# A decoder layer on one core: the squares of k, q and the gated sum move from GpSimd to ScalarE

### What does this kernel compute?

```python
def l2norm(x):                       # used on q and k
    return x * jax.lax.rsqrt(jnp.sum(x * x, -1, keepdims=True) + 1e-06)

q = short_conv_silu(hidden_states @ Wq, conv_q_w)      # k, v alike
...
o = wts[..., 0:1] * ms_out + wts[..., 1:2] * delta_out + wts[..., 2:3] * v_direct
o = o * jax.lax.rsqrt(jnp.mean(o * o, -1, keepdims=True) + 1e-05) * o_norm_w
```

### Which lines change?

ScalarE makes the squares with its Square function: those of k and q in new segments `k_sq` and `q_sq` right behind `k_act` and `q_act` (`v_sq` holds nothing), that of the gated sum in L's segment `gate`. GpSimd's stage F is gone, and so is its instruction in `gate`. ORDER has three more F segments, each right behind the F of an `_act`.

```diff
-    F=[name + part for name in "kvq" for part in ("", "_conv", "_act")],
+    F=[name + part for name in "kvq" for part in ("", "_conv", "_act", "_sq")],
...
-    "A2 R R B A2 B B A2 A2 R A2 A2 R R R A2 A2 B A2 B B R T2 A2 R F F B A2 B R B T2 R F A2 "
-    "B B T2 F F R A2 B R T2 R A2 B T2 T2 T2 B T2 T2 A2 T2 R F F F B B B L L A2 F L L L B L "
+    "A2 R R B A2 B B A2 A2 R A2 A2 R R R A2 A2 B A2 B B R T2 A2 R F F B A2 B R B T2 R F F "
+    "A2 B B T2 F F R A2 B R T2 R A2 B T2 T2 T2 B T2 T2 A2 T2 R F F F F B B B L L A2 F F L L "
...
                     act.activation(th[:, t % 2, :, :], y[:, :, :], ACT.Tanh).then_inc(sem["tanh"], 1)
+                    yield name + "_sq"
+                    if name != "v":
+                        act.wait_ge(sem["silu"], total("silu", i, n + 1))
+                        act.activation(sq[:, t, :, :], qk[:, t, :, :], ACT.Square)\
+                            .then_inc(sem["sq"], 1)
...
+                yield "gate"
+                act.wait_ge(sem["osum"], total("osum", i, 2))
+                act.activation(o2[:, :, :], o1[:, :, :], ACT.Square).then_inc(sem["osq"], 1)
                 yield "oT"
...
-            def stage_f(i):
-                for n, name, t in ((1, "k", 1), (3, "q", 0)):
-                    yield name + "_act"
-                    pool.wait_ge(sem["silu"], total("silu", i, n))
-                    pool.tensor_tensor(sq[:, t, :, :], qk[:, t, :, :], qk[:, t, :, :], ALU.mult)\
-                        .then_inc(sem["sq"], 1)
...
-                yield "gate"
-                pool.wait_ge(sem["osum"], total("osum", i, 2))
-                pool.tensor_tensor(o2[:, :, :], o1[:, :, :], o1[:, :, :], ALU.mult)\
-                    .then_inc(sem["osq"], 1)
```

More of the change, by code:

```diff
@@ L1959, in _ @@
                            zero[:, 0:NT * D]).then_inc(xe_zero, 16)
-            run(F=stage_f(0))
             pool.wait_ge(early_in, EARLY)
@@ L1969, in _ @@
                     ALU.mult).then_inc(sem["tapw"], 1)
-            run(F=stage_f(1), L=stage_l(0), A1=stage_a1(1))
+            run(L=stage_l(0), A1=stage_a1(1))
             pool.wait_ge(consts_in, CONSTS)
             pool.wait_ge(xe_zero, 16 * (ZERO_DMAS + 1))
-            run(B=stage_b(0), F=stage_f(2), L=stage_l(1),
+            run(B=stage_b(0), L=stage_l(1),
                 A1=stage_a1(2))
-            run(B=stage_b(1), R=stage_r(0), F=stage_f(3), L=stage_l(2),
+            run(B=stage_b(1), R=stage_r(0), L=stage_l(2),
                 A1=stage_a1(3))
             with pool.Fori(2, B - 2) as i:
-                run(B=stage_b(i), R=stage_r(i - 1), F=stage_f(i + 2),
-                    L=stage_l(i + 1), A1=stage_a1(i + 2))
+                run(B=stage_b(i), R=stage_r(i - 1), L=stage_l(i + 1), A1=stage_a1(i + 2))
             run(B=stage_b(B - 2), R=stage_r(B - 3), L=stage_l(B - 1))
```

### What did one profiled run look like?

How to read it: one execution, slowest core, us unless ns; L and a number is a source line. 1 busy time by engine, 2 the same in 40 slices (tenths; PEclk the granted TensorE clock), 3 DMA queues, 4 the chain that set the end, 5 groups by cost and what they waited for, 6 DMA issues and landing times.

```text
span 1408.6 us, 23518 instructions
## 1 busy us (share of the span) xinstructions
PE 1140.1 (81%) x8471; PEld 954.4 (68%) x8478; DVE 950.7 (67%) x2060; ACT 734.0 (52%) x961; POOL 395.2 (28%) x307
## 2 busy tenths in 40 slices
PE   5787889899799789879878979975342999999991
PEld 3676777677587677767667767643222899999991
DVE  5665865886987778789788787534142666666654
ACT  1323276676766856758666676565540333333330
POOL 4403203323512511711431351121121022222223
PEclk9899899999999999999999999986555999999996
DMA  8000173273363445237326235435812044444424
GB/s 340 31 1 1 29 171 78 58 160 82 94 144 69 109 108 121 72 93 161 83 51 155 68 95 123 109 88 143 253 28 73 5 110 110 110 108 109 110 28 134
DMA packets 46098, 141.35 MB, mean 100 GB/s; under 512 B 8893, under 2 KB 26278, under 8 KB 33449
## 3 DMA queue, kind: packets, MB, share of 16 engines
q1 hardware_dynamic: 36536, 122.26, 33.9%
q0 software_dynamic: 9456, 17.71, 5.8%
HBM read 117.26 MB, written 22.87 MB: 99 GB/s over the span
## 4 chain that ended last, share of the span: by engine, by line
PE 53%; DVE 21%; issue 9%; ACT 7%; DMA 6%; POOL 3%; SPq 1%; DVEq 0%; POOLq 0%; ACTq 0%
PE bank L607 48%; PE bank L610 4%; DMA nhat<-places 4%; DVE acc L1366 4%; DVE actx L1591 2%; DVE Ta L1379 1%; ACT nhat L1177 1%; DVE y L1325 1%; POOL XT L1856 1%; ACT nhat L1183 1%; DVE Tb L1379 1%; DMA msw<-in_msw 1%; DVE o L1471 1%; ACT gs L1060 1%; POOL XT L1859 1%
## 5 line engine op out<-in xcount | busy, mean ns | idle before, releaser
L1366 DVE SCALAR_TENSOR_TENSOR acc<-vpad,msw,acc 128x256 f32<-128x256 f32 x472 | 211.6, 510 | 3.5
L1177 ACT ACTIVATE nhat<-nhat,minus_place 120x2048 f32<-120x2048 f32 x80 | 159.8, 1997 | 27.3 <-DMA nhat<-places 27.3
L1183 ACT ACTIVATE nhat<-nhat 120x2048 f32<-120x2048 f32 x80 | 152.9, 1911 | 1.1
L1935 POOL DMA_INDIRECT y_rows<-ye,yrow_i x48 | 77.3, 1611 | 224.9 <-DVE ye L1740 216.8
L607 PE MATMUL bank<-w_part,hT_part 128*128 128x256 f32 x1152 | 140.1, 283 | 0.0
L607 PE MATMUL bank<-xeT_part,w_part 128*128 128x512 f32 (+1 forms) x768 | 137.8, 341 | 1.5 <-DVE xeT_part L1690 1.5
L607 PEld LDWEIGHTS bank<-w_part,hT_part 128*128 128x128 f32 x1152 | 138.7, 192 | 0.0
L607 PEld LDWEIGHTS bank<-xeT_part,w_part 128*128 128x128 f32 x768 | 120.1, 192 | 18.7 <-issue 1.9
L1060 ACT ACTIVATE W<-bank 128x512 f32<-128x512 f32 x144 | 83.6, 597 | 78.7 <-PE bank L607 72.6
L607 PE MATMUL bank<-nhat,tab 120*32 120x256 f32 x1280 | 94.4, 418 | 35.9 <-ACT gs L1060 30.5
L1885 POOL TENSOR_TENSOR prod<-gs,Qs 128x512 f32<-128x512 f32 x40 | 53.1, 1327 | 242.0 <-ACT gs L1060 241.6
(11 more groups left out here) (265 smaller groups left out, 2528.7 us busy)
## 6 DMA issues: line engine op xcount, KB each, us to landing
nhat<-places SPq DMA_DIRECT2D x80, 960.0 KB, 6.9
w<-in_w SPq DMA_DIRECT2D x16, 1024.0 KB, 10.0
expert_in<-gs POOLq DMA_DIRECT2D x6, 1056.0 KB, 13.0
xe<-expert_in SPq DMA_DIRECT2D x8, 792.0 KB, 6.1
xT<-in_xT SPq DMA_DIRECT2D x8, 256.0 KB, 2.9
o<-in_xT SPq DMA_DIRECT2D x8, 256.0 KB, 2.8
x_tok<-in_x_tok SPq DMA_DIRECT2D x8, 256.0 KB, 2.7
y_rows<-x SPq DMA_DIRECT2D x8, 256.0 KB, 2.7
```

The costliest lines, as they stand in the source:

```text
L1177: act.activation(nhat[b][:, :, :], nhat[b][:, :, :], ACT.Abs, bias=away[0:S2, 0:1]).then_inc(sem["near"], 1)
L1183: act.activation(nhat[NEAR[n]][:, :, :], nhat[NEAR[n]][:, :, :], ACT.Relu, scale=-1.0, bias=1.0).then_inc(sem["nhat"], 1)
L1366: ins = dve.scalar_tensor_tensor(dst, src, w, dst, ALU.mult, ALU.add)
L1935: pool.indirect_dma_start(out=y_dram, out_offset=bass.IndirectOffsetOnAxis(ap=yrow_i[j][:, t:t + 1], axis=0), in_=ye[j][:, t, :], in_offse ...
```

### What were the times without the change?

| what | value |
|---|---|
| median of three runs | 1401.82 us (1394.66 to 1410.77) |
| profiled execution | 1410.42 us, span 1408.6 us |
| TensorE matmul busy | 1140.1 us (81%) |
| VectorE busy | 950.7 us (67%) |
| ScalarE busy | 734.0 us (52%) |
| GpSimd busy | 395.2 us (28%) |
| chain that ended last | PE 53%, DVE 21%, issue 9%, ACT 7%, DMA 6%, POOL 3% |
| squares of k and q on GpSimd | 16, 16.8 us together |
| squares of the gated sum on GpSimd | 8, 9.8 us together |

### What did the forecast say?

TensorE was taken to bound the steady stretch, with waits crossing to in-order VectorE and ScalarE. Terms summed to 1.6 us for each of six batches, about 10 us, taken as 7 after absorption: 1409 us, range 1396 to 1422.

### Did it help?

Change in run time: +1.3%.

The changed kernel takes 1421.65 us (median of four runs, 1419.48 to 1428.49) where the kernel before takes 1402.59 us: a ratio of 1.0131 with a 95% interval of 1.0097 to 1.0166, 13.6 to 23.3 us slower. The profiled execution of the changed kernel took 1421.86 us; that of the kernel before, 1410.42 us, was one of its longest, so the two spans are only 11.4 us apart.

A forecast was written before the change was run, and what follows sets the result against it.

The forecast's parts named there:

- The removal from GpSimd: Sixteen squares of k and q, about 1.05 us each, and eight of the gated sum leave GpSimd; itself gives little.
- The wait at k: ScalarE waits 2.2 us for VectorE's product, squares 0.62; v's projection eviction moves 536.71 to about 539.5, VectorE held 1.4 us.
- At q nothing: Square of q on ScalarE: ScalarE was idle afterwards, so no cost.
- Some of it is absorbed: Of about 10 us over six full-pipeline batches, some vanishes in waits other engines would have had anyway, leaving 7 us.
- The gated sum, 0.2 us a batch: XT evictions 1.8 us later, VectorE's Tn about 1.0; against this Tn may fall from 1.53 to 0.69 us; net 0.2.
- The way to not slower: GpSimd's departure shortens Tn and more VectorE work beside it, TensorE's queued work fills the k wait; ends near 1396 us.

### Why was the prediction right about the direction and too small in size?

The forecast was a loss of 7 us, 1409 us; the kernel lost 19, 1421.65 us. That this lies in the range of 1396 to 1422 at all is luck: it is 0.35 us from its end, and one of the four executions took 1428.49 us. A loss of over 1%, which it became, had been given a chance of 0.27. The cause that the prediction named is the right one in kind: **squares whose inputs are not ready stand in ScalarE's list ahead of evictions that are, and wait and square together hold those back.** With all 24 squares still on ScalarE, but at places where their inputs were ready, and at the gated sum behind the evictions of XT and `gs`, the kernel took 1398.93 us, 0.9941 of the kernel before instead of 1.0131 of it. So it is not the squares' time on ScalarE as such, 24 times 0.63 us, that costs, but their places in its list. Nor is it the standing still alone: with only the waits at those places and the squares on GpSimd the kernel took 1409.46 us, 1.0033 of the kernel before, some 4.6 us.

What follows reads TensorE's lag: TensorE runs the same matmuls in both kernels, and the lag is how much later each starts in the changed one.

- **The removal from GpSimd gives little.** Right: GpSimd lost 27.1 us of work, and even where nothing was held back any more the kernel was only 0.3 to 0.9% faster than before.
- **The wait at k, 2.2 us plus 0.62, holds up the eviction of v's projection and so VectorE by 1.4 us a batch.** Both lengths were right: ScalarE waited 2.23 us and squared for 0.63, and VectorE stood still for 1.48 us. TensorE's lag rose by 1.57 us where the clock was full, and with the square of k alone put back on GpSimd that step was gone and the kernel took 1415.87 us, 1.0057 of the kernel before: k is worth about 10 us of the 19. But the step did not come over VectorE. In the lines below TensorE waits for `gT`, `cT` and `gs`, three other evictions that the square holds back: its lag rises by 0.81, 0.49 and 0.26 us behind them, 1.56 us in all in this batch. That the path named and the path taken cost nearly the same is luck.
- **At q nothing.** Right: the lag does not move there (0.01 us and less).
- **Some of it is absorbed, so 10 us become 7.** No row stood under this allowance. At k it failed: the lag stayed flat from there to the gated sum, and nothing of the 1.57 us was given back.
- **The gated sum, 0.2 us a batch.** This is the term that was mis-sized most. Putting the gated sum alone back on GpSimd brought 1412.44 us, 1.0063 of the kernel before: it is worth about 9.5 us, over 1 us a batch. The sum followed XT to VectorE's Tn and set the delay of about 1.0 us (measured 1.18) against GpSimd's departure (Tn fell from 1.53 to 0.69 us, as forecast). That path is nearly even. It left out the evictions of `gs` behind XT, and TensorE, which waits for those.

TensorE at the square of k in one batch, the kernel before and then the changed one (start, us, in brackets the idle time before and what ended it):

```profile
653.96 0.66 PE L610 MATMUL bank<-masks,gT 128*128 128x128 f32 x4
654.45 1.06 PE L607 MATMUL bank<-wr,cT 128*128 128x128 f32 x8
...
658.32 1.07 PE L607 MATMUL bank<-nhat,tab 120*32 120x256 f32 x16 [0.95 <-ACT gs L1060]
```

```profile
668.49 0.63 PE L610 MATMUL bank<-masks,gT 128*128 128x128 f32 x4 [0.74 <-ACT gT L1060]
669.37 1.16 PE L607 MATMUL bank<-wr,cT 128*128 128x128 f32 x8 [0.26 <-ACT cT L1060]
...
673.60 1.07 PE L607 MATMUL bank<-nhat,tab 120*32 120x256 f32 x16 [1.22 <-ACT gs L1060]
```

TensorE's matmuls of one batch behind the gated sum, in the kernel before and in the changed one:

```profile
702.53 1.07 PE L607 MATMUL bank<-nhat,tab 120*32 120x256 f32 x16 [1.42 <-ACT gs L1060]
703.85 1.15 PE L607 MATMUL bank<-Tb,Tn 128*128 128x128 f32 x8 [0.25 <-DVE Tn L1391]
706.18 1.16 PE L607 MATMUL bank<-Tb,Tn 128*128 128x128 f32 x8 [1.18 <-DVE Tn L1391]
```

```profile
719.61 1.91 PE L607 MATMUL bank<-nhat,tab 120*32 120x256 f32 x16 [3.21 <-ACT gs L1060]
721.45 2.83 PE L607 MATMUL bank<-Tb,Tn 128*128 128x128 f32 x16
```

TensorE is idle for 3.21 us instead of 1.42, and then the same 16 matmuls take 1.91 us instead of 1.07, the next 16 take 2.83 instead of 1.15 and 1.16: part of them run at half the clock. By the windows of the two traces, over just these matmuls (length of the stretch, busy time of TensorE, weight loads, VectorE, ScalarE, GpSimd, then the granted clock):

```profile
702.50:707.40 4.90, 3.44 (x35) 2.69 (x36) 4.80 (x4) 3.17 (x5) 4.20 (x4) 1.00 0.00 0
```

```profile
719.60:722.60 3.00, 2.99 (x21) 1.89 (x22) 2.93 (x3) 2.64 (x3) 2.92 (x2) 0.52 0.00 0
722.60:724.30 1.70, 1.70 (x15) 1.70 (x14) 1.63 (x3) 0.60 (x1) 1.70 (x2) 0.85 0.00 0
```

The clock is 1.00 (2.4 GHz) before and almost wholly 0.5 (1.2 GHz) in the first 3 us after the idle time. The gated sum's step in the lag was 1.72, 2.63, 1.37 and 1.36 us in the four batches where this product ran at the full clock before and at half for part of the time after. What the clock makes of it shows in the second batch, in the changed kernel and in the one with the square of k alone put back, which has the same gated sum:

```profile
250.60 1.07 PE L607 MATMUL bank<-nhat,tab 120*32 120x256 f32 x16 [1.69 <-ACT gs L1060]
251.60 2.32 PE L607 MATMUL bank<-Tb,Tn 128*128 128x128 f32 x16
```

```profile
247.69 1.07 PE L607 MATMUL bank<-nhat,tab 120*32 120x256 f32 x16 [1.70 <-ACT gs L1060]
248.69 3.40 PE L607 MATMUL bank<-Tb,Tn 128*128 128x128 f32 x16
```

Behind the same idle time the first ran at a granted clock of 1.00 and the step was 0.47 us; the second had 0.57 over its last 16 matmuls and the step was 1.71 us. So, as an estimate, about half a microsecond of a step is the delay, and the rest came with the lower clock. That a longer idle time brings the lower clock is likely but not isolated: of the five batches of the full pipeline, some part of this product ran at half clock in all five of the changed kernel, behind 2.6 to 3.3 us of idle TensorE, in one of the kernel before and in three where the gated sum was back on GpSimd, all four behind 1.42 us or less; with the waits alone in two, both behind 2.78 us.

- **The way to not slower**, GpSimd's departure shortening Tn. The first half is real, but hidden here: with the squares at later places VectorE's two instructions beside GpSimd's old square took 5.9 us less than before, and TensorE gained 0.70 to 0.85 us behind the gated sum in four batches; in the changed kernel the wait takes more than this gives. That the k wait is filled by TensorE's queued work did not come about: its lag rose by 1.57 us there.

The Trainium skill, "TensorE: Matmul & The Clock Gate", in the section "Architectural detail: the array is 16× 32×32, not 1× 128×128", calls ScalarE's and VectorE's queues strictly first in, first out; the 2.23 us of idle ScalarE with work behind it agree. The Trainium skill, "SBUF — State Buffer", section "Who interferes with whom", says that a VectorE instruction with two inputs in SBUF contends with a GpSimd instruction that reads SBUF; the 1.53 us of Tn beside GpSimd's square against 0.69 without agree.

### What carries over to other kernels?

When work moves to an engine that is idle half the time, its price is set less by its duration than by what stands behind it in that engine's list: place it where its input is already there, and behind the evictions that others wait for. Follow every instruction that the wait delays to its reader, not only the first one. A delay in front of TensorE can cost more than itself when the matmuls behind it then run at the lower clock.

### What was not expected of the hardware?

Waits on ScalarE without any work cost 4.6 us (1.0033 of the kernel before, 1.0005 to 1.0061), less than half of what their lengths suggested, since at the gated sum a delay of about 1.2 us was made up to within 0.01 to 0.22 us in six of the eight batches. With 0.63 us of square more at the same place, and the half clock in the product behind it, 1.36 to 2.63 us remained in four batches. Behind equal idle times of 1.69 and 1.70 us the same matmuls ran once at the full clock and once for the most part at half of it (1.00 and 0.57 granted), 2.32 and 3.40 us for sixteen of them.
